# First cross-attention of a two-layer decoder: K and Q in two row halves of the array, a work order for each engine, up to three batch groups in flight, two-bank work on VectorE

## The diff under test

K and Q of both batches are computed as a pair. For each step s the matmuls of batch 0 (array rows 0 to 63) and batch 1 (rows 64 to 127) alternate, into two banks. VectorE works on the two banks with one instruction (512 columns become 1,024); the K weights are negated once, so that a minimum gives the negative maximum directly. The sum x + y goes to GpSimd as one instruction, as do the copy of the new x (from ScalarE) and the low part of x for the next groups (from VectorE). Each engine has an order of its own, written as a text in which each tick mark is one group further back. The work of a group is spread over more passes of the loop. The buffers for exponentials go from two to four; one K pair and one Q pair of banks are in use.

The diff, cut to its core:

```diff
--- before.py
+++ after.py
@@ -116,7 +116,8 @@
         mhalf = keep("mhalf", [P, 32])
         onecol = keep("onecol", [P, 1])
 
-        pb = [ctx.enter_context(nc.psum_tensor(f"pb{i}", [P, 512], F32)) for i in range(8)]
+        banks = ctx.enter_context(nc.psum_tensor("banks", [P, 8 * 512], F32))
+        pb = [banks[:, i * 512:(i + 1) * 512] for i in range(8)]
 
         PVB = (pb[5], pb[7])
 
...
             x_blk = sb("x_blk", [P, P])
             x_eps = sb("x_eps", [P, 1])
 
-            x_ek = sb("x_ek", [P, 2, 512])
+            x_ek = sb("x_ek", [P, 4, 512])
             x_e = sb("x_e", [P, 4, 512])
...
             x_kz = sb("x_kz", [P, 8])
             x_krz = sb("x_krz", [P, 8])
-            x_qmx = sb("x_qmx", [P, 4, XH])
-            x_qs = sb("x_qs", [P, 4, XH])
-            x_qr = sb("x_qr", [P, 4, XH])
+            x_qmx = sb("x_qmx", [P, 2, 2 * XH])
...
-        XB = dict(k=(pb[0], pb[7]), q=(pb[1], pb[2]), kt=pb[3], qt=pb[4], gm=pb[5], out=pb[6])
+        XB = dict(k=(pb[0], pb[1]), q=(pb[2], pb[3]), kt=pb[4], qt=pb[5], gm=pb[6], out=pb[7])
+        x_k2 = banks[:, 0:1024].rearrange("p (b n) -> p b n", b=2)
+        x_q2 = banks[:, 1024:2048].rearrange("p (h d) -> p h d", h=2 * XH)
...
 
         def sp_xattn(sp):
             sp.wait_ge(A["proj_done"], 96)
...
+        def x_order(text):
+
+            out = []
+            for word in text.split():
+                kind = word.rstrip("'+")
+                age = -1 if word[-1] == "+" else word.count("'")
+                unit = int(kind[-1]) if kind[-1].isdigit() else 0
+                out.append((kind.rstrip("0123456789"), unit, age))
+            return out
+
+        X_PE = x_order("QT0' K3' KT2' M1'' Q3' KT3' QT1' OUT1'' KT4' XT''' QT2' KT5' Q0 QT3' KT6' VAR'' K0 KT7' "
+                     "QT4' Q1 G0' Q2 QT5' M0' KT0 K1 QT6' G1' QT7' KT1 K2 OUT0' ")
+        X_DVE = x_order("qs0' kn0' qm1' kz'' qs1' y''' m0'' kn1' sm0' bn''' qm2' kn2' xn''' qs2' sm1' kn3' m1'' "
+                     "qm3' qs3' sm2' sm3' xl''' qm0 ")
+        X_ACT = x_order("gt1'' qe1' kc1' qc7'' ke4' ke5' qe2' qc0' kc2' ke6' ke7' ch xhi kc3' qe3' qc1' kc4' "
+                     "xh''' qc2' kc5' sq'' qc3' kc6' ln'' qc4' oc'' kc7' rd'' gt0' ke0 ke1 qc5' qe0 qc6' ke2 "
+                     "kc0 ke3 ")
+        X_POOL = x_order("xl2 cl en4' en5' en6' en7' r'' en0 rs'' en1 en2 cp'' en3 ")
+
+        def x_run(eng, order, event, after=None):
+
+            first, last = -1, NT + 2
+            low, high = 4, NT - 1
+
+            def turn(p):
+                for kind, u, age in order:
+                    q = p - age
+                    if isinstance(p, int) and not 0 <= q < NT:
+                        continue
+                    event(kind, u, q)
+                    if after and isinstance(p, int):
+                        after(kind, u, q)
+            for p in range(first, low):
+                turn(p)
+            with eng.Fori(low, high) as p:
+                turn(p)
+            for p in range(high, last + 1):
+                turn(p)
 
...
+            def key_rows(s, q):
+                if s == 0:
+                    wait(pe, xs["csp"], q + 1)
+                wait(pe, xs["kexp"], 8 * q + 2 * s)
+                cols = slice(s * P, (s + 1) * P)
+                for w_part, c_part in ((x_wh, x_ch), (x_wh, x_cl), (x_wl, x_ch)):
+                    for b in range(2):
+                        r = slice(64 * b, 64 * b + 64)
+                        last = nc.tensor.matmul(XB["k"][b][:, :], w_part[r, 1, cols], c_part[r, :],
+                                                start=w_part is x_wh and c_part is x_ch, stop=w_part is x_wl)
+                        if w_part is x_wl:
+                            last.then_inc(xs["k"], 1)
+
+            def query_rows(s, q):
...
+                        pe.wait_ge(xs["bc"], 1)
+                wait(pe, xs["qsub"], 4 * q + s)
+                cols = slice(s * P, (s + 1) * P)
+                for x_part, w_part in ((x_xh, x_wh), (x_xh, x_wl), (x_xl, x_wh)):
+                    for b in range(2):
+                        r = slice(64 * b, 64 * b + 64)
+                        last = nc.tensor.matmul(XB["q"][b][:, :], x_part[r, cols], w_part[r, 0, :],
+                                                start=x_part is x_xh and w_part is x_wh, stop=x_part is x_xl)
+                        if x_part is x_xl:
+                            last.then_inc(xs["q"], 1)
+
...
+                elif kind == "G":
+                    wait(pe, xs["ekt"], 8 * q + 7 + u)
+                    wait(pe, xs[f"ctin{u}"], 16 * (q + 1))
+                    if u == 0:
+                        wait(pe, xs["sd"], q)
+                    else:
+                        wait(pe, xs["mr"], 2 * q + 1)
+                    for n in range(4):
+                        last = nc.tensor.matmul(XB["gm"][0:64, :], x_ct[:, u, n, :], x_ekT[:, u, n, :],
+                                                start=n == 0, stop=n == 3)
+                    last.then_inc(xs["g"], 1)
...
-                nc.scalar.activation(x_xh[:, :], xtile(q), ACT.Copy).then_inc(xs["xhi"], 1)
-
-            def run(p, events):
...
+                elif kind == "ke":
+                    wait(act, xs["kneg"], 4 * q + s + 1)
+                    wait(act, xs["kt"], 8 * q + u - 3)
+                    wait(act, xs["krz"], q)
+                    nc.scalar.activation(x_ek[:, u % 4, :], XB["k"][b][:, :], ACT.Exp, bias=x_knm[:, u:u + 1], scale=-1.0,
+                                         accum_out=x_kz[:, 4 * b + s:4 * b + s + 1]).then_inc(xs["kexp"], 1)
+                elif kind == "qe":
+                    rows = slice(2 * (u % 2), 2 * (u % 2) + 2)
+                    wait(act, xs["qsub"], 4 * q + u + 1)
+                    nc.scalar.activation(x_e[:, rows, :], x_e[:, rows, :], ACT.Exp).then_inc(xs["qexp"], 1)
...
+            def event(kind, u, q):
+                pair = slice(2 * (u % 2), 2 * (u % 2) + 2)
+                heads = x_e[:, pair, :].rearrange("p b (h d) -> p (b h) d", h=XH)
+                if kind == "kn":
+                    wait(dve, xs["k"], 8 * q + 2 * u + 2)
+                    wait(dve, xs["kexp"], 8 * (q - 1) + 2 * u + 2)
+                    nc.vector.tensor_reduce(x_knm[:, 2 * u:2 * u + 2], x_k2, AX_X, ALU.min).then_inc(xs["kneg"], 1)
+                elif kind == "qm":
+                    wait(dve, xs["q"], 8 * q + 2 * u + 2)
+                    nc.vector.tensor_reduce(x_qmx[:, u % 2, :], x_q2, AX_X, ALU.max).then_inc(xs["qmax"], 1)
+                elif kind == "qs":
+                    wait(dve, xs["qmax"], 4 * q + u + 1)
+                    wait(dve, xs["qn"], 8 * q + 2 * u - 2)
+                    nc.vector.tensor_tensor(
+                        heads, x_q2, x_qmx[:, u % 2, :].rearrange("p (h o) -> p h o", o=1).to_broadcast([P, 2 * XH, XD]),
+                        ALU.subtract).then_inc(xs["qsub"], 1)
+                elif kind == "sm":
+                    wait(dve, xs["qexp"], 4 * q + u + 1)
+                    nc.vector.tensor_reduce(x_qs[:, u % 2, :], heads, AX_X, ALU.add).then_inc(xs["qsum"], 1)
+                    wait(dve, xs["qsum"], 4 * q + u + 1)
+                    nc.vector.reciprocal(x_qr[:, u % 2, :], x_qs[:, u % 2, :]).then_inc(xs["qrec"], 1)
...
+                elif kind == "y":
+                    wait(dve, xs["rd"], q + 1)
+                    wait(dve, xs["oc"], q + 1)
+                    wait(dve, xs["r"], q)
+                    nc.vector.scalar_tensor_tensor(x_y[:, :], x_oc[:, :], x_bg[:, 1:2], x_rd[:, :], ALU.mult,
+                                                   ALU.mult).then_inc(xs["y"], 1)
+                elif kind == "bn":
...
+        def input_low(pool, q):
+            wait(pool, xs["xhi"], q + 1)
+            nc.gpsimd.tensor_tensor(x_xl[:, :], xtile(q), f32(x_xh[:, :]), ALU.subtract).then_inc(xs["xsp"], 1)
...
+                elif kind == "r":
+                    wait(pool, xs["y"], q + 1)
+                    wait(pool, ln_done, 8 + q)
+                    nc.gpsimd.tensor_tensor(x_r[:, :], x_y[:, :], xtile(q), ALU.add).then_inc(xs["r"], 1)
...
+                elif kind == "cp":
+                    wait(pool, ln_done, 8 + q + 1)
+                    carry_waits(pool, pool_passed)
+                    nc.gpsimd.tensor_copy(xtile(q), x_xn[:, :]).then_inc(xs["xcp"], 1)
...
```

More of the change, by code:

```diff
@@ L195, in program @@
             x_krz = sb("x_krz", [P, 8])
[L196 to L198 removed]
+            x_qmx = sb("x_qmx", [P, 2, 2 * XH])
+            x_qs = sb("x_qs", [P, 2, 2 * XH])
+            x_qr = sb("x_qr", [P, 2, 2 * XH])
             x_gt = sb("x_gt", [64, 2, 512])
@@ L1048, in pe_xattn @@
             pe.wait_ge(xs["u_out"], 1)
-            def run(p, events):
[L1051 to L1103, removed]
-                        wait(pe, xs["osq"], q)
[L1105 to L1122, removed]
-                        last.then_inc(xt_done, 1)
@@ L1124, in pe_xattn @@
-            x_run(run)
-            with pe.Fori(2, NT - 1) as p:
```

(182 more changed lines are left out.)

194 lines of the change are left out of this document (48 added, 146 removed).

## What the kernel has to compute

```python
def _L0_xattn_ref(x, context, Wq, Wkv, Wout, b_out, g):
    HEADS = 8
    DIM_HEAD = 64
    scale = DIM_HEAD ** (-0.5)
    q = jnp.einsum('oc,bcn->bon', Wq, x)
    kv = jnp.einsum('oc,bcn->bon', Wkv, context)
    k, v = jnp.split(kv, 2, axis=1)
    ...
    q = jax.nn.softmax(split_heads(q), axis=-2) * scale
    k = jax.nn.softmax(split_heads(k), axis=-1)
    v = split_heads(v)
    ctx = jnp.einsum('bhdn,bhen->bhde', k, v)
    out = jnp.einsum('bhde,bhdn->bhen', ctx, q)
    ...
    out = jnp.einsum('oc,bcn->bon', Wout, out) + b_out[None, :, None]
    mean = jnp.mean(out, axis=1, keepdims=True)
    var = jnp.var(out, axis=1, keepdims=True)
    return (out - mean) * jax.lax.rsqrt(var + 1e-05) * g
...
    x = _layernorm(x + _L0_xattn_ref(x, ctx_4096, L0_xattn_Wq, L0_xattn_Wkv, L0_xattn_Wout, L0_xattn_b_out, L0_xattn_g), axis=-1)
```

## Where the time went without the edit

| what | before |
|---|---|
| time, median of 3 (lowest to highest) | 2505.59 us (2502.17 to 2510.26) |
| profiled execution: its time | 2508.61 us |
| profiled execution: its span | 2506.8 us |
| mean granted clock of TensorE | 0.962 |
| TensorE matmul (PE) busy | 2412.6 us (96%) |
| VectorE (DVE) busy | 1198.5 us (48%) |
| ScalarE (ACT) busy | 787.2 us (31%) |
| GpSimd (POOL) busy | 738.8 us (29%) |

### One profiled run, no edit

The page is one execution under the profiler, slowest core; times in us unless marked ns, Lnnn a source line. Parts: engine busy times, 40 slices in busy tenths (PEclk is TensorE's granted clock), DMA queues, the critical chain, the costliest instruction groups (busy, mean ns, idle before and its releaser), DMA issues.

```text
span 2506.8 us, 35240 instructions
## 1 busy us (share of the span) xinstructions
PE 2412.6 (96%) x12594; PEld 1927.3 (77%) x12594; DVE 1198.5 (48%) x2215; ACT 787.2 (31%) x1512; POOL 738.8 (29%) x686
## 2 busy tenths in 40 slices
PE   8999999999999989998999999999899999999987
PEld 6888888876555557776788888887788888888876
DVE  2444443447777753435343444445345444543565
ACT  2222222223666652221322222222133233322220
POOL 4122212203222226444322122211444333333232
PEclk9999999998999999999999999999789999999989
DMA  4111111100000033220201111110111011101000
GB/s 136 43 39 38 38 38 42 33 18 11 15 11 15 10 113 125 78 73 25 70 27 35 38 42 40 38 31 1 56 43 39 18 33 38 42 21 33 17 30 34
DMA packets 51409, 101.84 MB, mean 41 GB/s; under 512 B 8592, under 2 KB 11152, under 8 KB 50832
## 3 DMA queue, kind: packets, MB, share of 16 engines
q1 hardware_dynamic: 51344, 100.97, 12.7%
HBM read 98.85 MB, written 2.10 MB: 40 GB/s over the span
## 4 chain that ended last, share of the span: by engine, by line
PE 81%; DVE 7%; issue 6%; POOL 3%; ACT 2%; DMA 0%; DVEq 0%; POOLq 0%; ACTq 0%; SPq 0%
PE pb L257 21%; PE pb L259 19%; PE pb L258 19%; PE pb L528 7%; PE pb L581 4%; PE pb L540 2%; PE pb L1092 2%; PE pb L1106 2%; PE pb L568 2%; POOL f_wl L1540 1%; PE pb L1073 1%; POOL f_il L1548 1%; PE pb L1080 1%; DVE x_kmx L1250 1%; DVE x_qmx L1259 1%
## 5 line engine op out<-in xcount | busy, mean ns | idle before, releaser
L257 PE MATMUL pb<-xTh,wh 128*128 128x512 f32 x1024 | 424.6, 415 | 10.0 <-DVE xTl L1800 8.6
L259 PE MATMUL pb<-xTh,wl 128*128 128x512 f32 x1024 | 409.2, 400 | 0.0
L258 PE MATMUL pb<-xTl,wh 128*128 128x512 f32 x1024 | 408.8, 399 | 0.0
L823 DVE TENSOR_TENSOR X<-pb,X 128x512 f32<-128x512 f32 x192 | 132.8, 692 | 415.7 <-PE pb L259 415.6
L257 PE MATMUL pb<-woh,oth 128*128 128x512 f32 x768 | 322.6, 420 | 0.3
L258 PE MATMUL pb<-wol,oth 128*128 128x512 f32 x768 | 307.9, 401 | 0.0
L259 PE MATMUL pb<-woh,otl 128*128 128x512 f32 x768 | 307.6, 400 | 0.0
L893 POOL TENSOR_TENSOR sc_sb<-sc_sb,rs 128x512 f32<-128x512 f32 x96 | 100.0, 1045 | 678.1 <-DVE rs L790 678.1
L657 ACT ACTIVATE q_sb<-pb 128x512 f32<-128x512 f32 x192 | 114.6, 597 | 434.3 <-PE pb L259 434.3
L257 PEld LDWEIGHTS pb<-xTh,wh 128*128 128x128 f32 x1024 | 196.2, 192 | 52.8 <-issue 10.4
L259 PEld LDWEIGHTS pb<-xTh,wl 128*128 128x128 f32 x1024 | 195.0, 190 | 48.1
(11 more groups left out here) (209 smaller groups left out, 4218.3 us busy)
## 6 DMA issues: line engine op xcount, KB each, us to landing
raw<-in_a_in SPq DMA_DIRECT2D x144, 256.0 KB, 2.7
raw<-in_a_out SPq DMA_DIRECT2D x96, 256.0 KB, 2.6
f_q<-in_f_q SPq DMA_DIRECT2D x21, 512.0 KB, 3.9
f_s<-in_f_s SPq DMA_DIRECT2D x21, 512.0 KB, 5.4
X<-in_x SPq DMA_DIRECT2D x1, 2048.0 KB, 10.9
x_craw<-in_ctx SPq DMA_DIRECT2D x8, 256.0 KB, 2.6
x_ct<-in_ctxT_pair SPq DMA_DIRECT2D x16, 128.0 KB, 2.1
f_c<-in_ctxT SPq DMA_DIRECT2D x2, 1024.0 KB, 5.1
```

Source lines behind the costliest of these rows:

```text
L257: nc.tensor.matmul(out, w_hi, x_hi, start=start, stop=False)
L258: nc.tensor.matmul(out, w_hi, x_lo, start=False, stop=False)
L259: return nc.tensor.matmul(out, w_lo, x_hi, start=False, stop=stop)
L823: nc.vector.tensor_tensor(xtile(n), bank[:, :], xtile(n), ALU.add).then_inc(A["x_added"], 1)
```

## Forecast, written ahead of the run

TensorE was taken to bound the stage: 31.4 us of work plus 1.5 us of waits give a 33 us group in place of 39, saving 42 to 46 us; forecast 2462 us, 2444 to 2490 in 8 cases of 10.

## On the chip

Change in run time: -1.7%.

| what | before | after |
|---|---|---|
| time, median (lowest to highest) | 2505.74 us (2502.17 to 2510.26) | 2464.74 us (2464.07 to 2465.46) |
| ratio to before, 95% interval | | 0.9831 (0.9817 to 0.9845) |
| profiled execution: its span | 2506.8 us | 2463.7 us |

The account below looks back on a forecast made before the run.

Parts of the forecast that it names:

- TensorE bounds the stage, and what leaves VectorE only makes room: Changed stage: TensorE busy 37.6 us of a 39.0 us group, VectorE 30.6; only work leaving TensorE shortens the group.
- the order covers it: K steps: waits for a 1.3 us reduction and two exponentials, some 4 us of a quarter group's 8, hidden by the order.
- Halves run together: K and Q matmuls on TensorE: paired halves overlap fully, eight triples cost about 6.4 us, a group loses 6.2 us.
- TensorE's work of 31.4 us after the change: TensorE in one group: about 31.4 us needed once K and Q overlap, with transposes, G, M, OUT and VAR staying.
- 1.5 us of waits: One group: 1.5 us of waits added to TensorE's work, giving 33 us in place of 39.
- Over seven or eight groups that is 42 to 46 us: Whole stage: the shorter group, 33 us in place of 39, saves 42 to 46 us over seven or eight groups.
- the 26 estimated: VectorE in one group: 26 us of work after losing the sum and low part of x, below TensorE but close.
- Filling and draining change little, one way or the other: Start and end of the changed stage: little change in either direction, no size given.

## Looking back

### Why the prediction was right in its size and incomplete in its cause

The main cause of the 41 us is that the K and Q matmuls of two batches run at the same time in the two halves of TensorE's array, in a schedule that lets TensorE use this. Neither is enough alone. Time of one group in the middle of the stage, at full clock:

| | halves one after the other | halves at the same time |
|---|---|---|
| old shared order, one-bank work, two buffers | 39.2 us (kernel before, 2506 us) | 39.3 us (2497 us) |
| own orders, two-bank work, four buffers | 38.6 us (2521 us) | 33.05 us (the change, 2465 us) |

In the changed kernel with both batches put on one half the group grew by 5.5 us and the kernel by 56.5 us; in the kernel before, with the overlap added to TensorE's steps alone, TensorE's work fell from 37.8 to 33.3 us in 39, and the group stayed at 39.3.

- "TensorE bounds the stage, and what leaves VectorE only makes room." Half right. TensorE was busy for 37.6 us in a stretch of 39.0. But a second limit stood close behind: in the order shared by all engines, the chain of waits of the kernel before already ran through VectorE for 16.4 us in a row. With the overlap added to TensorE's steps alone, it ran through VectorE for 27.7 us but for 1.3, then through the long products of TensorE, 39.3 us in all. The 1.3 us come from how the overlap was added there (the first K of a group had to wait for the low part of x), so the shared order itself holds the group at about 38 us, an estimate from that one trace. The prediction took 33 us to follow from TensorE's sum and gave the order one sentence ("the order covers it"). It came true because the change brings new orders; the same sum for the overlap alone would have missed by some 35 us.
- "Halves run together", read from three M matmuls beside a K matmul: right. The term was a little too large. Eight pairs of K and Q triples cost 8 x 0.89 = 7.1 us, not 6.4, and saved 5.5 us in each group, not 6.2.
- TensorE's work of 31.4 us after the change, taken as the 37.6 us of its busy time before less 6.2: too small by 1.6 us. 0.7 of it is the term above. The rest is the start: with both batches on one half, where TensorE never waits, the changed schedule takes 38.6 us and not 37.6.
- "1.5 us of waits": none; TensorE is busy for all 33.05 us of a group. That the sum still gave 33 is luck: the work was set too low by about what the waits were set too high.
- "Over seven or eight groups that is 42 to 46 us": seven or eight times 6 us is 42 to 48. The stage has six full intervals between groups, and their shorter work gave 37.3 us; the seventh belongs to draining.
- The Trainium skill's page "TensorE: Matmul & The Clock Gate" says in "Part 3: Packing small matmuls — row/col tiling" that matmuls in different row groups run concurrently; the trace agrees (two in 0.40 us, where one took 0.39). The same page of the Trainium skill also says that matmuls start strictly in program order. With three of one half issued ahead of three of the other, the fourth started with the first, and the kernel took the same 2465 us; here the measurement decides.
- VectorE: 24.6 us for a group in place of the 26 estimated. With the sum put back on it, 25.2 us, the kernel took 2463.1 us: what leaves VectorE does only make room, once each engine has its own order. In the old order, moving the sum and the low part of x to GpSimd made the kernel with the overlap 24.5 us slower. The Trainium skill's page "TensorEngine Tiling (Array Packing)" warns in "PSUM Bottleneck" that a faster TensorE can leave the emptying of PSUM as the limit. The runs agree in direction: with the overlap in the old order, the chain ran through the reductions that read PSUM.
- "Filling and draining change little, one way or the other": near in sum (filling -5.5 us, draining +9.9), wrong in part. Draining got longer: two weight tiles of the next stage stood ahead of the last copy of Q on ScalarE, and with them put behind it, draining took 24.9 us in place of 31.4 and the kernel 7.4 us less. Filling isn't safe either: in the new schedule with both batches on one half, the product that closes the first group came 86.1 us after the last x, against 71.7 in the kernel before and 66.2 after the change, with the granted clock at 0.50 and 0.59 in two stretches of 20 us. How much of that is the deeper schedule and how much the clock isn't separated.
- Not foreseen: two of the six full intervals of before took 42.4 us, with the granted clock at 0.91 and 0.92 in stretches of theirs, and none did so in after. That is 6.4 of the 43.7 us that the six lost; the other 37.3 are six times 6.2 us. So the total came close in part by luck: the 6.4 us that nobody counted stand against the 9.9 us that draining lost.

What stays open: which part of the new schedule (the orders, the two-bank work with its fewer hand-offs, four buffers, or groups spread over more passes) carries it. They were run only together, and so were the copy and the low part of x on GpSimd. That the sum on GpSimd doesn't carry it was run. Nor was the overlap run in the old order without the added wait for the low part of x.

### What to carry to other kernels

A busy share of 96% doesn't say that an engine is the only limit. Before a price taken off it is counted as time, ask what the chain of waits would run through if that work were gone: here the chain of the kernel before ran through VectorE for 16.4 us of a group, and with TensorE's K and Q made shorter in the common order of steps a group still took 39.3 us. When the end of one stage prepares the next, look at what stands behind the borrowed work in the same engine's queue.

### What the runs showed of the hardware

Matmuls in rows 0 to 63 and 64 to 127 with their own banks don't keep program order between the halves: the six of a pair take 0.89 us whether they are issued in turn or three and three, against 1.58 us in one half.

TensorE's granted clock fell for short stretches, and waits alone don't tell when. In the middle of the stage before, TensorE waited for 7.1 us in all between 640 and 880 us, and the stretches from 710 to 750 and from 789 to 831 us had a granted clock of 0.91 and 0.92. Two rows of its timeline show the same G product at full clock and in the second of these stretches:

```profile
754.95 3.65 PE L1092 MATMUL pb<-x_ekT,x_ct 128*64 128x512 f32 x8
...
795.46 5.55 PE L1092 MATMUL pb<-x_ekT,x_ct 128*64 128x512 f32 x8
```

From 620 to 840 us of after, where TensorE hardly waited, every stretch had 1.00. But in the kernel before with the overlap added, TensorE waited more, 16.5 us between 691 and 809 us, and every stretch of it had 1.00 as well. What made the clock fall stays open.
